# A quarter of the pair products with the batch on the partitions, summed over e on VectorE, and xt as a ring

## What was changed

In 8 of the 16 blocks (`ROW_BLOCKS`), the products with blocks 0 to 3 (two full steps) are computed the other way round: the activations `xt` of 128 rows are the weights and four kernel columns (512 floats) are streamed, so that the batch lies on the partitions of `t_ps`. Each such block gives two "rows" steps, one for each 128 rows of the pass, 16 in a pass; the number of steps in a pass stays 68. VectorE multiplies such a buffer with the gathered, untransposed fields (`nat`) into `rprod`, and after the multiply of the next step one `tensor_reduce` sums `rprod` over e, 16 sums for each partition, into `row_pij`. That is a quarter of the pairs: 128 of 496. Once a pass TensorE transposes `row_pij` back and ScalarE copies it into the last quarter of `pij`. The rows steps are put behind at least three other steps each.

`xt` holds two passes instead of four, as a ring; the gathers have six buffers instead of four, and blocks 0 to 3 of a pass keep their own (`nat`, three passes). Blocks of later passes are transposed earlier.

```diff
-GBUFS = 4
+RSLOTS = 4
+GBUFS = 6
+NAT = 4
+NAT_BUFS = 3
+XT_PASSES = 2
 KCOLS = FIELDS * (FIELDS - 1) // 8
 KCHUNK = 8
 KCHUNKS = -(-KCOLS // KCHUNK)
 K_AHEAD = 6
 Q_UNITS = 64
-UNITS = 2 * KCOLS
-QUARTERS = -(-UNITS // Q_UNITS)
+QUARTERS = 4
+SUM_QUARTERS = QUARTERS - 1
+ROW_QUARTER = QUARTERS - 1
 GROUP_UNITS = 8 * WIDE
-LEAD = 3
+LEAD = 6
+FIRST_LEAD = 2
 LATE_BLOCKS = 8
+ROW_BLOCKS = (4, 5, 6, 8, 9, 10, 12, 14)
+ROW_GAP = 3
+ROW_PAIRS = 4 * NAT
+MIX_LEAD = 8
+PIJ_PLACE = 10
...
+def by_rows(step):
+    return step.kind == "block" and step.at[0] in ROW_BLOCKS and step.at[1][0] < NAT
+
+
+def pass_steps():
+
+    out, waiting, since = [], [], 0
+    for step in COLUMN_STEPS:
+        if by_rows(step):
+            if step.at[1][0] == 0:
+                for t in range(BT):
+                    rows = Step("rows", (step.at[0], t), 0)
+                    rows.col = step.col
+                    waiting.append(rows)
+            continue
+        out.append(step)
+        since += 1
+        if waiting and since >= ROW_GAP:
+            out.append(waiting.pop(0))
+            since = 0
+    assert not waiting
     return out
...
+def pij_rows():
+
+    rows = {}
+    for step in (PASS_STEPS[i] for i in SUM_STEPS):
+        for i in range(step.wide):
+            for h in range(2):
+                q, v = divmod(step.unit + 2 * i + h, Q_UNITS)
+                j, others = step.factors(i, h)
+                for half, other in enumerate(others):
+                    rows[j, other] = P * q + 32 * (v % 4) + 2 * (v // 4) + half
+    for k, n in enumerate(ROW_BLOCKS):
+        for h in range(2):
+            for other in range(2 * NAT):
+                rows[2 * n + h, other] = P * ROW_QUARTER + ROW_PAIRS * k + 2 * NAT * h + other
+    return rows
...
+        lead = LEAD if b >= BLOCKS else FIRST_LEAD if b >= LATE_BLOCKS else 0
+        place = min(first[b] - lead, nxt)
+        if b >= BLOCKS:
+            place = min(place, (b - 3) * SPP // BLOCKS)
+        places[b] = nxt = max(place, 0)
+    order = [(places[b], 0, b) for b in range(NBLOCKS)]
+    order += [((p + 1) * SPP + PIJ_PLACE, 1, p) for p in range(PASSES - 1)]
+    order.sort()
+    order.append((NSTEPS, 1, PASSES - 1))
...
-        xt = sb("xt", [P, NBLOCKS * ROWS])
+        xt = sb("xt", [P, XT_PASSES * BLOCKS * ROWS])
         kw = sb("kw", [P, KCOLS, P])
         prod = sb("prod", [P, PSLOTS, 2, HALF])
+        rprod = sb("rprod", [P, RSLOTS, 2, 2 * NAT, DIM])
         gathered = [sb(f"gathered{i}", [P, BT, P]) for i in range(GBUFS)]
+        nat = [sb(f"nat{i}", [P, BT, NAT, P]) for i in range(NAT_BUFS)]
+        row_pij = [sb(f"row_pij{i}", [P, BT, len(ROW_BLOCKS), 2, 2 * NAT]) for i in range(2)]
...
+        def source(b):
+
+            p, n = divmod(b, BLOCKS)
+            if n < NAT:
+                return nat[p % NAT_BUFS][:, :, n, :], nat_in[p % NAT_BUFS][n], 2 * BT * 16 * (p // NAT_BUFS + 1)
+            r = p * (BLOCKS - NAT) + n - NAT
+            return gathered[r % GBUFS], block_in[r % GBUFS], 2 * BT * 16 * (r // GBUFS + 1)
+
+        def xt_at(b):
+            return (b // BLOCKS % XT_PASSES * BLOCKS + b % BLOCKS) * ROWS
...
+                if n >= NAT and p * (BLOCKS - NAT) + n - NAT >= GBUFS:
+                    before = p * (BLOCKS - NAT) + n - NAT - GBUFS
+                    pool.wait_ge(transposed, JOB_OF_BLOCK[before // (BLOCKS - NAT) * BLOCKS
+                                                          + before % (BLOCKS - NAT) + NAT] + 1)
+                elif n == 0 and p >= NAT_BUFS:
+                    pool.wait_ge(prod_ready, (p - NAT_BUFS) * SPP + ROW_STEPS[-1] + 1)
...
+            def transpose(j):
+                kind, n = JOBS[j]
+                if kind == 0:
+                    src, arrived, count = source(n)
+                    pe.wait_ge(arrived, count)
+                else:
+                    src = row_pij[n % 2].rearrange("p t k h f -> p t (k h f)")
+                    pe.wait_ge(reduced, (n + 1) * len(ROW_STEPS))
...
+                if step.kind == "rows":
+                    at = xt_at(p * BLOCKS + step.at[0]) + step.at[1] * P
+                    for h in range(2):
+                        mm = pe.matmul(t_ps[:, s % TBUFS, h, :], xt[DIM * h:DIM * (h + 1), at:at + P],
+                                       kw[DIM * h:DIM * (h + 1), step.col:step.col + NAT, :]
+                                       .rearrange("p c n -> p (c n)"), start=True, stop=True)
...
+                for s in steps:
+                    step = PASS_STEPS[s % SPP]
+                    for i in range(step.wide):
+                        for h in range(2):
+                            w = step.unit + 2 * i + h
+                            c = w % Q_UNITS // 4
+                            mm = pe.matmul(acc[32 * (w % 4):32 * (w % 4) + 32, 0:ROWS], sel[:, 30 - 2 * c:62 - 2 * c],
+                                           prod[:, (p * len(SUM_STEPS) + step.number) % PSLOTS, h,
+                                                i * ROWS:(i + 1) * ROWS],
+                                           start=(c == 0), stop=(closes_quarter(g) and w > units[-1] - 4))
...
+                if m == 1:
+                    transpose(JOB_OF_PIJ[PASSES - 1])
...
+            def multiply_rows(s):
+                p, step = s // SPP, PASS_STEPS[s % SPP]
+                r = p * len(ROW_STEPS) + step.number
+                dve.wait_ge(t_ready, s + 1)
+                if r >= RSLOTS:
+                    dve.wait_ge(reduced, r - RSLOTS + 1)
+                x = nat[p % NAT_BUFS][:, step.at[1], :, :].rearrange("p m n -> p (m n)")
+                nc.vector.tensor_tensor(rprod[:, r % RSLOTS, :, :, :].rearrange("p h f e -> p h (f e)"),
+                                        t_ps[:, s % TBUFS, :, :], x.unsqueeze(1).to_broadcast([P, 2, HALF]),
+                                        ALU.mult).then_inc(prod_ready, 1)
+
+            def reduce_rows(s):
+                p, step = s // SPP, PASS_STEPS[s % SPP]
+                r = p * len(ROW_STEPS) + step.number
+                n, t = step.at
+                if step.number == 0 and p >= 2:
+                    dve.wait_ge(transposed, JOB_OF_PIJ[p - 2] + 1)
+                dve.wait_ge(prod_ready, s + 1)
+                nc.vector.tensor_reduce(row_pij[p % 2][:, t, ROW_BLOCKS.index(n), :, :],
+                                        rprod[:, r % RSLOTS, :, :, :], mybir.AxisListType.X,
+                                        ALU.add).then_inc(reduced, 1)
 
             for g in range(NGROUPS):
                 for s in group(g)[0]:
-                    multiply(s)
+                    if PASS_STEPS[s % SPP].kind == "rows":
+                        multiply_rows(s)
+                    else:
+                        multiply(s)
+                    if s and PASS_STEPS[(s - 1) % SPP].kind == "rows":
+                        reduce_rows(s - 1)
...
+            def evacuate(j):
+                kind, n = JOBS[j]
+                act.wait_ge(transposed, j + 1)
+                at = j % WIDE * ROWS
+                if kind == 0:
+                    if n // BLOCKS >= XT_PASSES:
+                        act.wait_ge(prod_ready, (n // BLOCKS - XT_PASSES + 1) * SPP)
+                    dst = xt[:, xt_at(n):xt_at(n) + ROWS]
+                else:
+                    dst = pij_sb[:, ROW_QUARTER, n * ROWS:(n + 1) * ROWS]
+                copy(dst, tp[:, at:at + ROWS]).then_inc(x_ready, 1)
```

More of the change, by code:

```diff
@@ L41, in __init__ @@
         self.kind, self.at, self.wide = kind, at, wide
+        self.col = self.unit = self.number = None
     def q_block(self, h):
-        if self.kind == "block":
+        if self.kind in ("block", "rows"):
             return self.at[0]
@@ L80, in pass_steps @@
                 out.append(Step("cross", late // 2 - 1, 1))
+    col = 0
+    for step in out:
+        step.col = col
+        col += step.wide
+    assert col == KCOLS
+    return out
+COLUMN_STEPS = column_steps()
+def by_rows(step):
[16 more added lines that the diff above has]
+    assert not waiting
     return out
@@ L86 @@
 NSTEPS = PASSES * SPP
-FIRST_COL = [sum(s.wide for s in PASS_STEPS[:i]) for i in range(SPP + 1)]
-assert FIRST_COL[-1] == KCOLS
-def unit_factors():
[L93 to L101, removed]
+SUM_STEPS = [i for i, s in enumerate(PASS_STEPS) if s.kind != "rows"]
@@ new lines @@
+ROW_STEPS = [i for i, s in enumerate(PASS_STEPS) if s.kind == "rows"]
+for _n, _i in enumerate(SUM_STEPS):
+    PASS_STEPS[_i].number = _n
+    PASS_STEPS[_i].unit = 2 * sum(PASS_STEPS[i].wide for i in SUM_STEPS[:_n])
+for _n, _i in enumerate(ROW_STEPS):
+    PASS_STEPS[_i].number = _n
+UNITS = 2 * sum(s.wide for s in PASS_STEPS)
+assert len(ROW_BLOCKS) * ROW_PAIRS == P and UNITS + 2 * NAT * len(ROW_BLOCKS) == 2 * KCOLS
+def unit_factors():
+    return [[s.factors(i, h) for h in range(2)] for s in COLUMN_STEPS for i in range(s.wide)]
@@ new lines @@
```

(79 more changed lines are left out.)

61 lines of the change are left out of this document (30 added, 31 removed).

## What the kernel has to compute

```python
e = stack([tbl_f[ids[:, f]] for f in range(32)], axis=1)        # 1024 x 32 x 64
rows, cols = np.triu_indices(32, k=1)                           # 496 pairs
p, q = e[:, rows, :], e[:, cols, :]
pij = einsum('bpe,dpe,bpd->bp', p, L0_rec_kernel, q)            # kernel: 64 x 496 x 64
z = pij @ L0_rec_W.T + L0_rec_b                                 # 256 wide
h = concatenate([z, dense_ctx], axis=1)                         # 272 wide
h = maximum(h @ W_top1 + b_top1, 0)                             # 512
h = maximum(h @ W_top2 + b_top2, 0)                             # 256
y = h @ W_top3                                                  # 1024 x 1
```

## Where the time went without the edit

| what | before |
|---|---|
| median of 3 runs | 472.12 us (471.49 to 473.07) |
| the profiled execution | 470.18 us, span 468.4 us |
| PE busy | 439.1 us (94%) |
| DVE busy | 295.2 us (63%) |
| ACT busy | 93.0 us (20%) |
| POOL busy | 241.9 us (52%) |
| granted TensorE clock, mean | 0.982 |

### Profiler output for the unedited kernel

How to read it: one execution, slowest core, us unless ns; L and a number is a source line. 1 busy time by engine, 2 the same in 40 slices (tenths; PEclk the granted TensorE clock), 3 DMA queues, 4 the chain that set the end, 5 groups by cost and what they waited for, 6 DMA issues and landing times.

```text
span 468.4 us, 9718 instructions
## 1 busy us (share of the span) xinstructions
PE 439.1 (94%) x4232; PEld 279.5 (60%) x4232; DVE 295.2 (63%) x280; ACT 93.0 (20%) x206; POOL 241.9 (52%) x260
## 2 busy tenths in 40 slices
PE   2668999999889999999899999998999999999997
PEld 1345667666556766766466766674666667664442
DVE  0037687787668787877486877694778878770000
ACT  1342111101321211110331201013312120102112
POOL 5777777733577775433777774337777710000000
PEclk9959999999999999999899999998999999999999
DMA  8624354200111111000111111001111100000000
GB/s 274 199 70 120 96 139 118 49 15 13 18 29 27 29 28 24 15 15 15 27 27 29 27 27 21 13 13 22 28 29 27 29 7 1 1 1 1 0 0 0
DMA packets 13579, 19.05 MB, mean 41 GB/s; under 512 B 6209, under 2 KB 6849, under 8 KB 13538
## 3 DMA queue, kind: packets, MB, share of 16 engines
q0 software_dynamic: 8192, 8.40, 9.8%
q1 hardware_dynamic: 5346, 10.04, 6.8%
HBM read 18.42 MB, written 0.00 MB: 39 GB/s over the span
## 4 chain that ended last, share of the span: by engine, by line
PE 84%; POOL 8%; issue 3%; DMA 2%; DVE 1%; ACT 1%; ACTq 0%; DVEq 0%
PE t_ps L312 46%; PE acc L329 24%; PE t_ps L355 9%; POOL gathered L266 8%; PE tp L282 4%; DVE prod L408 1%; DMA gathered<-tbl_dram,idx 1%; ACT mixed L423 1%; DMA idx<-ids_dram 1%; PE t_ps L380 0%; ACT xt L423 0%; ACTq L154 0%; DVEq L407 0%; ACTq L435 0%
## 5 line engine op out<-in xcount | busy, mean ns | idle before, releaser
L408 DVE TENSOR_TENSOR prod<-t_ps,xt 128x1024 f32<-128x1024 f32 (+1 forms) x240 | 272.1, 1184 | 120.2 <-PE t_ps L312 119.1
L266 POOL DMA_INDIRECT gathered<-tbl_dram,idx x256 | 241.7, 944 | 134.1 <-issue 73.5
L312 PE MATMUL t_ps<-xt,kw 64*128 64x256 f32 x1984 | 249.1, 393 | 5.7 <-ACT xt L423 3.5
L312 PEld LDWEIGHTS t_ps<-xt,kw 64*128 64x128 f32 x1984 | 184.7, 189 | 56.0 <-issue 31.7
L329 PE MATMUL acc<-prod,sel 128*32 128x256 f32 x1984 | 122.9, 385 | 0.0
L329 PEld LDWEIGHTS acc<-prod,sel 128*32 128x32 f32 x1984 | 57.5, 110 | 55.4 <-issue 13.6
L423 ACT ACTIVATE xt<-tp 128x256 f32<-128x256 f32 x64 | 24.6, 384 | 264.4 <-PE tp L282 264.3
L423 ACT ACTIVATE mixed<-xt 64x256 f32<-64x256 f32 (+1 forms) x96 | 46.6, 486 | 7.1 <-DVE prod L408 5.5
L282 PE MATMUL tp<-ident,gathered 128*128 128x128 f32 x128 | 28.9, 308 | 12.4 <-ACT xt L423 10.6
L282 PEld LDWEIGHTS tp<-ident,gathered 128*128 128x128 f32 x128 | 13.3, 145 | 35.6 <-issue 32.7
L355 PE MATMUL t_ps<-pij,w_eff 128*128 128x512 f32 x64 | 27.7, 594 | 0.0
(11 more groups left out here) (11 smaller groups left out, 9.5 us busy)
## 6 DMA issues: line engine op xcount, KB each, us to landing
kw<-kraw_dram SPq DMA_DIRECT2D x15, 512.0 KB, 4.5
gathered<-tbl_dram,idx POOLq DMA_INDIRECT x256
prod<-w_pair_dram SPq DMA_DIRECT2D x1, 512.0 KB, 5.0
prod<-w_dram SPq DMA_DIRECT2D x1, 512.0 KB, 5.0
w_sb<-w_dram SPq DMA_DIRECT2D x1, 512.0 KB
kw<-kraw_dram SPq DMA_DIRECT2D x1, 256.0 KB, 2.7
idx<-ids_dram SPq DMA_DIRECT2D x1, 128.0 KB, 2.4
ident<-ident_dram SPq DMA_DIRECT2D x1, 64.0 KB, 4.3
```

Source lines behind the costliest of these rows:

```text
L266: pool.indirect_dma_start(out=gathered[b % GBUFS][:, t, DIM * half:DIM * (half + 1)], out_offset=None, in_=tables[f], in_offset=bass.Indir ...
L312: mm = pe.matmul(t_ps[:, s % TBUFS, h, i * ROWS:(i + 1) * ROWS], kw[DIM * h:DIM * (h + 1), col + i, :], xt[DIM * h:DIM * (h + 1), at:at + ...
L408: nc.vector.tensor_tensor(prod[:, s % PSLOTS, :, 0:n], t_ps[:, s % TBUFS, :, 0:n], x, ALU.mult)\
```

## Measured

Change in run time: +1.3%.

The changed kernel took 478.25 us (476.92 to 479.43, 4 runs) against 472.11 us of the kernel before on the same chip: a ratio of 1.0134, 95% interval 1.0103 to 1.0164. It is slower by 1.3%, and 462 us were forecast.

A forecast was written before the change was run, and what follows sets the result against it. TensorE bounds the kernel before from about 42 us to the tower, VectorE after the change. 472 - 12 (three passes, about 4 us each) + 2.5 (first pass 2, last transpose 0.5) gives 462 us, range 453 to 473.

The forecast's parts named there:

- 2.5 us lost elsewhere: Outside the three later passes: 2 us charged to the first pass and 0.5 us for the last transpose.
- TensorE's relief: TensorE in a pass: 7.7 us of sums removed, 0.45 us of transposes added, another 1.6 us saved; about 89 us needed.
- the row steps were put at 0.9 us: TensorE's 16 row steps a pass: two 512-column matmuls side by side at 0.9 us, saving another 1.6 us.
- VectorE becomes the bound: VectorE in a pass: 74 us busy plus 16 reductions of 1.1 us, 17.6 us, makes 92 us.
- The later passes: Three passes, each 94 us instead of 98 us: about 4 us gained each, 12 us in all.
- 2 us for interplay: In a pass, both engines nearly full with three product buffers hold each other up: 94 us instead of VectorE's 92 us.
- The last pass: Counted as one of three passes that gain about 4 us each.
- The first pass: Gains nothing; row steps of blocks 4 to 6 come later, leaving less work while gathers arrive: 2 us charged.
- The way to slower that was named: A reduction nearer 2 us than 1.1, or starting late: VectorE 106 us a pass, about 500 us; slower 0.16.

## Review

### Why the prediction was wrong

The measured time was 478.25 us, where 462 us had been forecast and the kernel before took 472.11 us: the direction was wrong too. The cause of the miss is the order in which work is asked for, not the amount of it. VectorE's added work costs as much (24.0 us less with each reduction cut short to 8 of its 64 values), but that was in the forecast; the order was not. The change did relieve TensorE. But it moved the first use of block 6 up to the fifth step of a pass, ahead of blocks 4 and 5, and it dropped the rule that kept the transposes of two blocks at least one step apart.

- At each of the three seams between passes the transposes of blocks 4, 5 and 6 then stand in a row behind ScalarE's copies. VectorE idles 7.7 to 8.0 us there, and TensorE falls to its lower clock. With these transposes one to a step and a few steps earlier, and no other edit, the changed kernel took 459.16 us, 19.1 us less.
- In the first pass the fifth step waits for a later gather (VectorE starts it at 43.17 us instead of 36.00). With the four row steps of blocks 4 and 5 put back in their place, the first pass with its seam ended 11.6 us sooner and the kernel took 469.95 us.

The forecast added up 12 us gained in the three later passes and 2.5 us lost elsewhere. The traces have 1.6 us gained and 10.7 us lost. Step by step:

- **TensorE's relief: right, its end point partly by luck.** A pass was to fall from 98 us to 89 us of TensorE's time. With smooth seams a middle pass took 95.7 us without the change (TensorE busy 298.24 of 300 us) and 88.8 us with it when the reductions were cut short as well (TensorE busy 199.75 of 200 us). So the relief is 6.9 us and not 9. The 98 us held a seam, 2.3 us too much, and the row steps were put at 0.9 us against 1.0 us for a full step, 1.6 us a pass, which they did not save: 1.07 against 1.06 us, in the kernel with smooth seams and short reductions. The two errors nearly cancel.
- **VectorE becomes the bound: right.** 1.1 us a reduction and 92 us of VectorE a pass were estimated. The reductions lasted 1.206 us with starts 1.13 us apart, and with smooth seams a middle pass took 92.4 us, VectorE busy 293.44 of 300 us. Of the 6.9 us that TensorE gave up, VectorE took back 3.6. The Trainium skill, "VectorE: DVE Perf Modes", section "The perf-mode tier table (the rule you actually need)", has `tensor_reduce` at 1x only, as `tensor_tensor` in fp32; by that rule a reduction costs what a multiply of the same elements costs, and the trace agrees (1206 against 1213 ns).
- **The later passes: the step that failed.** Each was taken as the greater of two sums of work plus 2 us for interplay, 94 us against 98, and that three times. For the two middle passes what failed is the stretch in which TensorE and VectorE both stand and no work sum says so. The seam is a chain through three engines: VectorE's mixed multiply, ScalarE's six copies (2.85 us), ScalarE's copy of a block, TensorE's next transpose. It lengthens when the transposes are asked for together. The kernel before lost about 3.6 us a pass by its seam (99.3 us on average, and 95.7 with earlier transposes, copies placed apart and two more gather buffers), the changed one 6.5 us (98.9 against 92.4). A middle pass therefore moved by -6.9 + 3.6 + 2.9 = -0.4 us instead of -4. The diff showed it: each block is placed by its first use and no later than the block behind it, block 6 was now used first, and the step between two places was gone.
- **The last pass was no middle pass.** It was to gain 4 us too, has no seam, and moved from 89.2 to 88.6 us; with smooth seams on both sides it took 88.4 without the change and 88.6 with it. No next pass is transposed there, so TensorE was busy 88.7 us in it before the change, against 96.2 in a middle pass. VectorE, with the change, was busy 86.4 us in it against 90.3 in a middle pass with smooth seams, and with short reductions it took 82.4 us. So there VectorE's new work ate the whole gain.
- **The lower clock: not thought of.** At the second seam the granted clock was 1.00 until 231 us, 0.62 in the next microsecond and 0.50, that is 1.2 instead of 2.4 GHz, from 232 to 238 us. It fell while TensorE stood still for 2.90 us and came back after TensorE had been busy again from 233 us on; 32 sums took 3.21 instead of 1.93 us. The kernel with spread transposes shows 1.00 from 100 to 400 us. The Trainium skill, "TensorE: Matmul & The Clock Gate", section "Part 1: The HAM clock gate (the "warmup" mystery)", says the half rate is the resting state and activity lifts it; this trace agrees, with the fall in the idle stretch and the rise in the busy one.
- **The first pass: the right mechanism, mis-sized.** 2 us were charged for less work while gathers arrive; the first pass with its seam ended 10.5 us later. Spreading the seam took back 4.9 of them, so some 5.6 us belong to the late start; the split is rough, since in that run the start was itself 1.3 us later. The row steps of the first blocks were looked at as a few steps delayed; what counts is the next step in the order, since TensorE takes them in order: it stood 4.59 us waiting for block 6's gather, and VectorE 8.91 us. TensorE's clock was then 0.50 until 50 us, where the kernel before had 1.00 from 36 us on.
- **The way to slower that was named, a reduction near 2 us, did not happen.** The kernel got slower by another way.

What stays open: how much would be left if the first pass alone kept the old order. Placing the row steps of blocks 4 and 5 in their own place cost later passes what it gave them at the seam, and a kernel with that edit and the earlier transposes together was not run. Nor was it tried which half of the seam edit does the work, one transpose to a step or the earlier place. That being apart is enough is suggested by the kernel with the row steps of blocks 4 and 5 in their own place: its transposes stand two steps apart and no earlier, and TensorE worked through the second seam without a break.

### What to carry to other kernels

When steps are reordered, ask of each step what it needs for the first time, and compare those places with the old ones, above all in the first pass, where the input still arrives, and at the seam of two passes, where buffers are prepared. A sum of busy time for each engine is a floor: it misses places where several in-order queues wait on each other, so the idle time by place (which step, which releaser) has to be read before it is assumed to stay. Not all passes are alike either: the last one prepares no next one, so it can have another bound. And moving work from a full engine to one that is three quarters full is bounded by the second: here, in a middle pass, 6.9 us were given and 3.6 taken back.

### What the hardware showed that was not expected

- A reduction of 128x1024 float32 in SBUF took 1206 ns and one of 128x128 took 274 ns, with 16 results for each partition either way. So in these two sizes its time goes by the elements read: (1206 - 274)/896 = 1.04 ns each.
- Four matmuls of 64 rows by 256 columns and two of 64 by 512 took the same time for the same columns: 160.5 us for 152 steps and 56.7 us for 53, 1.06 and 1.07 us a step, in the kernel with spread transposes and short reductions. Fewer and longer instructions gained nothing here.
- A stop of TensorE was paid for again afterwards: after 2.90 and 0.56 us of standing it was busy without a break from 233 us, at a granted clock of 0.50 until 238 us, and VectorE had to wait another 3.02 us in that stretch.
- The lower clock came behind short stops as well: with four row steps in a row TensorE stood 1.03, 0.85, 1.03 and 0.75 us between 235 and 244 us, none longer, and the granted clock then read 0.50 from 244 to 247 us.
